# Banded attention inside a fused layer: 104-query blocks replaced by pairs of 32-query blocks, heads stacked on the partitions

### What is the reference?

```python
xn = _layernorm(x)                                   # x: (4, 4096, 1024)
q = (xn @ wq.T).reshape(B, L, 16, 64)                # rms-normed per head
k = (xn @ wk.T).reshape(B, L, 4, 64)                 # rms-normed per head
v = (xn @ wv.T).reshape(B, L, 4, 64)                 # head h uses key/value head h % 4
rel = pos[None, :] - pos[:, None]
masked = (rel > 0) | (rel < -16)                     # a query sees itself and 16 keys before it
bias = jnp.where(masked, -inf, slopes[h] * rel)
out = softmax(q @ k.T / 8 + bias) @ v
x + out @ wo.T + sigmoid(xr @ W_r.T) * (square(relu(xk @ W_k.T)) @ W_v.T)
```

### Which lines change?

A round is now a pair of 32-query blocks with all 16 heads; 8 rounds per tile. A block of 32 queries needs 48 keys. Four head groups lie on the partitions (4 x 32 queries), the other heads side by side in the free dimension. Each score product is a 64x32 tile of the array with 48 moving columns, 32 of them a round; a round has 4 transposes of 128x128 and 8 value products, each a 64x64 tile with 128 moving columns. The value transposes become 32 products with the identity per tile, in 64-column tiles. The masks shrink, both are loaded at the start, and both PSUM buffers are re-cut. Three steps of the next tile's layer norm move to other slots.

```diff
-QL = 104
-SUBTILES = [(0, 104), (104, 104), (208, 104), (312, 104), (416, 96)]
-NHALF = 2 * len(SUBTILES)
+QB = 32
+KB = 48
+NPAIR = TILE // (2 * QB)
...
-            SY.dma_start(out=mask[:, :], in_=c_mask0[:, :]).then_inc(d_mask, 16)
+            SY.dma_start(out=mask0[:, :], in_=c_mask0[:, :]).then_inc(d_mask, 16)
+            SY.dma_start(out=mask[:, :], in_=c_mask[:, :]).then_inc(d_mask, 16)
...
-                for c in range(4):
-                    for par in range(2):
-                        col = 128 * (4 * par + c)
-                        mm = T.matmul(psX[0:ql, col:col + kw], Q3[64 * par:64 * par + 64, 4 * hh + c, qo:qo + ql],
-                                      K3[64 * par:64 * par + 64, c % 2, qo:qo + kw], start=True, stop=True)
+                for sub in range(2):
+                    qo = 2 * QB * p + QB * sub
+                    for b in range(2):
+                        for g in range(4):
+                            for par in range(2):
+                                col = 512 * par + 128 * b + 64 * sub
+                                mm = T.matmul(psX[32 * g:32 * g + 32, col:col + KB],
+                                              Q3[64 * par:64 * par + 64, 2 * g + b, qo:qo + QB],
+                                              K3[64 * par:64 * par + 64, b, qo:qo + KB], start=True, stop=True,
+                                              tile_position=(64 * par, 32 * g))
...
-                for c in range(4):
-                    for par in range(2):
-                        col = 512 * (c % 2) + ql * (2 * par + c // 2)
-                        sl = 4 * par + c
-                        tr = T.transpose(psY[0:kw, col:col + ql], pbuf[n % 2][0:ql, kw * sl:kw * sl + kw],
-                                         ident[0:ql, 0:ql])
+                for kv in range(4):
+                    tr = T.transpose(psY[:, 128 * kv:128 * kv + 128], pbuf[p % 2][:, 128 * kv:128 * kv + 128],
+                                     ident[:, :])
...
                 for b in range(2):
-                    for par in range(2):
-                        mm = T.matmul(psZ[64 * par:64 * par + 64, 2 * ql * b:2 * ql * b + 2 * ql],
-                                      vbuf[0:kw, 256 * ss + 128 * b + 64 * par:256 * ss + 128 * b + 64 * par + 64],
-                                      ptbuf[0:kw, 4 * QL * b + 2 * ql * par:4 * QL * b + 2 * ql * par + 2 * ql],
-                                      start=True, stop=True)
+                    for sub in range(2):
+                        for par in range(2):
+                            out = psZ[64 * par:64 * par + 64, 512 * sub:512 * sub + 256].rearrange(
+                                "p (g b q) -> p g b q", g=4, b=2)[:, :, b, :]
+                            vc = 256 * p + 128 * b + 64 * par
+                            mm = T.matmul(out, vbuf[64 * sub:64 * sub + KB, vc:vc + 64],
+                                          ptbuf[64 * sub:64 * sub + KB, 256 * par + 128 * b:256 * par + 128 * b + 128],
+                                          start=True, stop=True, tile_position=(64 * sub, 64 * par))
...
-                        for gq, (qo, ql) in enumerate(SUBTILES):
-                            for c in range(2):
-                                dst = psX[0:ql + 16, 128 * c:128 * c + 128] if gq == 4 else \
-                                    psY[0:ql + 16, 256 * gq + 128 * c:256 * gq + 128 * c + 128]
-                                tr = T.transpose(dst, VT3[:, c, qo:qo + ql + 16], ident[:, :])
+                        for p in range(NPAIR):
+                            for b in range(2):
+                                col = 256 * (p % 4) + 128 * b
+                                for sub in range(2):
+                                    ko = 2 * QB * p + QB * sub
+                                    tr = T.matmul((psX, psZ)[p // 4][64 * sub:64 * sub + 64, col:col + 128],
+                                                  VT3[:, b, ko:ko + 64], ident[:, :], start=True, stop=True,
+                                                  tile_position=(0, 64 * sub))
...
-                    if 29 <= k <= 56 and (k - 29) % 3 == 0:
+                    if 29 <= k <= 50 and (k - 29) % 3 == 0:
                         qk(t, (k - 29) // 3)
...
-                if NHALF * t + n >= 2:
-                    V.wait_ge(t_tr, NHALF * t + n - 1)
-                V.tensor_tensor(p, psX.rearrange("q (h k) -> q h k", h=8)[0:ql, :, 0:kw], m, op=ALU.add)
+                if NPAIR * t + p >= 2:
+                    V.wait_ge(t_tr, NPAIR * t + p - 1)
+                V.tensor_tensor(P4, S4, m.rearrange("p (a s k) -> p a s k", a=2, k=KB), op=ALU.add)
...
-                        S.copy(ptbuf.rearrange("p (b t) -> p b t", b=2)[0:kw, :, 0:4 * ql],
-                               psY.rearrange("p (b t) -> p b t", b=2)[0:kw, :, 0:4 * ql]).then_inc(s_pt, 1)
+                        S.copy(ptbuf[:, :], psY[:, :]).then_inc(s_pt, 1)
```

More of the change, by code:

```diff
@@ L19 @@
 KW = TILE + HALO
-QL = 104
-SUBTILES = [(0, 104), (104, 104), (208, 104), (312, 104), (416, 96)]
-NHALF = 2 * len(SUBTILES)
+VW = TILE + 32
+QB = 32
+KB = 48
+NPAIR = TILE // (2 * QB)
 NEG = -1e30
@@ L41, in _mask @@
 def _mask(first):
-    kw = QL + 16
     sl = np.array([2.0 ** (-0.5 * (h + 1)) for h in range(NH)], dtype=np.float64)
[L44 to L51, removed]
+    m = np.full((4, QB, 2, 2, 2, KB), NEG, dtype=np.float64)
+    for g in range(4):
+        for par in range(2):
+            for b in range(2):
+                for i in range(QB):
+                    for sub in range(2):
+                        for j in range(i, i + 17):
+                            if first and sub == 0 and j < 16:
+                                continue
+                            m[g, i, par, b, sub, j] = sl[4 * g + 2 * b + par] * (j - i - 16)
+    return m.astype(np.float32).reshape(128, 8 * KB)
 def _consts():
@@ L78, in build_program @@
     c_ident = inp("c_ident", [128, 128])
-    c_mask0 = inp("c_mask0", [QL, NH * (QL + 16)])
-    c_mask = inp("c_mask", [QL, NH * (QL + 16)])
+    c_mask0 = inp("c_mask0", [128, 8 * KB])
+    c_mask = inp("c_mask", [128, 8 * KB])
     c_sel = inp("c_sel", [128, 96])
@@ L99, in build_program @@
     kbuf = sb("kbuf", [128, 2 * KW])
-    vtbuf = sb("vtbuf", [128, 2 * KW])
-    vbuf = sb("vbuf", [QL + 16, 5 * 256])
+    vtbuf = sb("vtbuf", [128, 2 * VW])
+    vbuf = sb("vbuf", [128, NPAIR * 256])
     s1buf = sb("s1buf", [128, 512])
@@ L106, in build_program @@
     aux = sb("aux", [128, 1024])
[L107 to L111, removed]
+    mask0 = sb("mask0", [128, 8 * KB])
+    mask = sb("mask", [128, 8 * KB])
+    pbuf = [sb("p0", [128, 512]), sb("p1", [128, 512])]
+    ptbuf = sb("ptbuf", [128, 512])
+    nmx = sb("nmx", [128, 8])
+    psum_l = sb("psum_l", [128, 16])
     ident = sb("ident", [128, 128])
@@ L129, in build_program @@
     psX = pm("psX", [128, 1024])
-    psY = pm("psY", [128, 1024])
-    psZ = pm("psZ", [128, 512])
+    psY = pm("psY", [128, 512])
+    psZ = pm("psZ", [128, 1024])
     EPS_LN = scal[:, 0:1]
@@ L145, in build_program @@
     K3 = chunks(kbuf, KW)
-    VT3 = chunks(vtbuf, KW)
+    VT3 = chunks(vtbuf, VW)
     T3D = [chunks(b, 256) for b in tbuf]
@@ L155, in build_program @@
     SRC = {"xn": XN, "xk": XK3, "xr": XR3, "ka": KA, "o": Q3}
+    BCAST = [psX[:, 0:512], psX[:, 512:1024], psY[:, 0:512], psZ[:, 512:1024]]
     stat = pbuf[0][:, 0:512]
@@ L332, in segment @@
                     elif j == J_O:
-                        T.wait_ge(s_o, NHALF * t + NHALF)
+                        T.wait_ge(s_o, NPAIR * t + NPAIR)
                     if bi > 0:
@@ L368, in segment, with qk @@
                 mm.then_inc(t_seg, 1)
[L370 to L373, removed]
+            def qk(t, p):
+                if p == 0:
                     T.wait_ge(v_app, 10 * t + 10)
                 else:
-                    T.wait_ge(v_sub, NHALF * t + n)
-                for c in range(4):
-                    for par in range(2):
-                        col = 128 * (4 * par + c)
-                        mm = T.matmul(psX[0:ql, col:col + kw], Q3[64 * par:64 * par + 64, 4 * hh + c, qo:qo + ql],
-                                      K3[64 * par:64 * par + 64, c % 2, qo:qo + kw], start=True, stop=True)
-                mm.then_inc(t_qk, 1)
@@ L397, in pv @@
[L397 to L402, removed]
[L403 to L408 removed]
+                    T.wait_ge(v_sub, NPAIR * t + p)
@@ new lines, in qk, with transposes, pv @@
+                mm.then_inc(t_qk, 1)
+            def transposes(t, p):
+                T.wait_ge(v_norm, NPAIR * t + p + 1)
+                T.wait_ge(s_pt, NPAIR * t + p)
+                for kv in range(4):
+                    tr = T.transpose(psY[:, 128 * kv:128 * kv + 128], pbuf[p % 2][:, 128 * kv:128 * kv + 128],
+                                     ident[:, :])
+                tr.then_inc(t_tr, 1)
+            def pv(t, p):
+                T.wait_ge(s_pt, NPAIR * t + p + 1)
```

(139 more changed lines are left out.)

18 lines of the change are left out of this document (3 added, 15 removed).

### What did one profiled run look like?

One profiled execution on the slowest core, in us unless ns is written; L12 is line 12 of the kernel. 1 busy time (PEld: TensorE's weight loads), 2 busy tenths in 40 slices (PEclk: granted clock), 3 DMA queues, 4 the chain that ended last, 5 costly groups with the idle time before them and its releaser, 6 DMA issues.

```text
span 1307.9 us, 17990 instructions; the slowest of 8 cores (1301.8 to 1307.9 us)
## 1 busy us (share of the span) xinstructions
PE 1253.1 (96%) x6522; PEld 1043.6 (80%) x6522; DVE 752.0 (57%) x774; ACT 292.2 (22%) x375; POOL 141.0 (11%) x84
## 2 busy tenths in 40 slices
PE   2799999999799999999999999999999999999997
PEld 2588788877688878888888878888888887888886
DVE  1854778888852247675844146776665225657431
ACT  1010235421001124541101113542100112344100
POOL 0000000034210000003420000002331000000241
PEclk9799999999899999999999999999999999999999
DMA  6264444363487443454469443335448443435331
GB/s 183 78 224 135 160 143 160 127 212 129 157 212 238 144 124 119 129 153 138 135 179 246 150 129 129 118 123 179 128 146 196 159 145 115 128 116 188 122 123 65
DMA packets 61519, 195.63 MB, mean 150 GB/s; under 512 B 7722, under 2 KB 8106, under 8 KB 61434
## 3 DMA queue, kind: packets, MB, share of 16 engines
q1 hardware_dynamic: 61434, 194.49, 48.6%
HBM read 163.01 MB, written 31.46 MB: 149 GB/s over the span
## 4 chain that ended last, share of the span: by engine, by line
PE 87%; DVE 6%; DVEq 3%; issue 1%; SPq 1%; ACT 1%; DMA 0%; POOLq 0%; ACTq 0%
PE psC L365 33%; PE psB L365 22%; PE psA L365 21%; PE psX L380 3%; PE psZ L405 2%; PE psY L393 2%; DVEq L684 2%; PE psZ L412 1%; PE psX L416 1%; DVE xnbuf L557 1%; SPq L216 1%; DVEq L634 1%; DVE p L548 1%; DVE p L637 0%; DMA knw<-c_knw 0%
## 5 line engine op out<-in xcount | busy, mean ns | idle before, releaser
L365 PE MATMUL psC<-t,ring 128*128 128x256 f32 x2112 | 483.6, 382 | 11.7 <-DVE u2buf L604 10.6
L365 PEld LDWEIGHTS psC<-t,ring 128*128 128x128 f32 x2112 | 398.4, 191 | 78.8 <-issue 25.9
L365 PE MATMUL psB<-t,ring 128*128 128x256 f32 x704 | 161.0, 382 | 0.0
L365 PE MATMUL psA<-xnbuf,ring 128*128 128x256 f32 x640 | 147.9, 384 | 5.6 <-DVE xnbuf L557 5.6
L365 PEld LDWEIGHTS psB<-t,ring 128*128 128x128 f32 x704 | 131.8, 190 | 25.7 <-issue 8.7
L365 PEld LDWEIGHTS psA<-xnbuf,ring 128*128 128x128 f32 x640 | 121.8, 192 | 25.4 <-issue 8.4
L921 POOL TENSOR_TENSOR rbuf<-rbuf,xrbuf 128x512 f32<-128x512 f32 x8 | 12.7, 1589 | 948.8 <-DVE rbuf L609 948.8
L797 ACT COPY s1buf<-psA 128x512 f32<-128x512 f32 x44 | 25.6, 581 | 398.8 <-PE psA L365 365.0
L616 DVE TENSOR_TENSOR c22buf<-s1buf,psC 128x512 f32<-128x512 f32 x44 | 30.3, 688 | 122.3 <-PE psC L365 121.5
L604 DVE TENSOR_TENSOR u2buf<-s1buf,psC 128x512 f32<-128x512 f32 x44 | 30.3, 688 | 94.0 <-PE psC L365 91.2
L365 PE MATMUL psB<-xnbuf,ring 128*128 128x256 f32 x320 | 72.3, 378 | 0.0
(11 more groups left out here) (148 smaller groups left out, 1411.8 us busy)
## 6 DMA issues: line engine op xcount, KB each, us to landing
ring<-w_raw SPq DMA_DIRECT2D x132, 512.0 KB, 3.9
ring<-w_sum SPq DMA_DIRECT2D x132, 512.0 KB, 3.3
w_sum<-ring SPq DMA_DIRECT2D x44, 512.0 KB, 3.4
xbuf<-xin SPq DMA_DIRECT2D x8, 1024.0 KB, 10.7
xrbuf<-xin SPq DMA_DIRECT2D x16, 512.0 KB, 10.0
yout<-rbuf SPq DMA_DIRECT2D x16, 512.0 KB, 9.7
aux<-w_raw SPq DMA_DIRECT2D x11, 512.0 KB, 5.7
mask<-c_mask SPq DMA_DIRECT2D x2, 780.0 KB
```

What stands on the lines that cost most here:

```text
L365: mm = T.matmul(bank[:, co, :], w[:, 256 * ch + 128 * co: 256 * ch + 128 * co + 128], mov[:, ch, :], start=(s in (0, 1, 4) and ch == 0 and ...
```

### What were the times without the change?

| | before |
|---|---|
| time, median of 3 runs (lowest to highest), us | 1336.07 (1310.56 to 1393.93) |
| the profiled execution's own time, us | 1309.44 |
| its span, us | 1307.9 |
| TensorE (PE) busy, us | 1253.1 (96%), 6,522 matmul records |
| VectorE (DVE) busy, us | 752.0 (57%) |
| ScalarE (ACT) busy, us | 292.2 (22%) |
| GpSimd (POOL) busy, us | 141.0 (11%) |
| chain of waits: share of PE, of DVE | 87%, 6% |

### What did the forecast say?

TensorE was taken to bound the kernel. Transposes -14, value products -7, scores 0, value transposes +9, gaps -5 and VectorE waits -4 gave -21 us, from a profiled 1309 to about 1290; forecast 1292 us, range 1264 to 1322.

### Did it help?

New time over old: 0.9596, so faster.

The changed kernel is faster: the ratio to the kernel before is 0.9596, with a 95% interval of 0.9554 to 0.9637, so about 53 us of 1,310.

A forecast was written before the change was run, and what follows sets the result against it.

The forecast's parts named there:

- TensorE bounds the kernel, its attention phases count in full: Whole kernel: TensorE is busy 96% of the span, so its attention time counts in full while VectorE's is hidden.
- Transposes, 14 us gained: Attention rounds: four transposes of 128 columns instead of eight of 104, 13 us in all against 27.
- the price of the value transposes: Value transposes, 64 records of 128 columns a tile: 3.3 us against about 1.1, 9 us more in all.
- its slow case: Small score and value tiles do not overlap: scores 23 us more, value products no gain, value transposes 18 us; about 1335 us.
- Scores, no gain: Attention rounds: 32 records of 48 columns at 40 ns each, 41 us in all against 40 before.
- Value products, 7 us gained: Attention rounds: 16 records of 128 columns instead of 8 of 208, 27 us in all against 34.
- Waits for VectorE, 4 us of 10.6 gained: TensorE's waits for VectorE's `u2buf`, 10.6 us: VectorE's shorter softmax passes save 4 us of the path.
- Gaps at phase starts, 5 us: Starts of attention phases on TensorE: eight fewer rounds save some 5 us of gaps.
- The strongest way to the other side: Score and value tiles do not overlap, small records keep the old pace or worse: about 1335 us; chance of over 2% slower 0.12.

### Why was the prediction right, and where its sum was too small?

The main cause of the outcome is TensorE's own time in the attention phases. The scores went from 39.6 to 24.2 us, the value products from 33.7 to 19.1, and the transposes of the probabilities from 27.5 to 13.1: 44.4 us less, of which dearer value transposes took back 9.8. The other 16.1 us came out of the product slots. That makes 50.7 of a 51.4 us shorter span, where the prediction had 21 us. It gave 1292 us, with a range of 1264 to 1322, and the measured median is 1271.46. That it lies in the range is partly luck: the profiled execution took 1258.09 us, below the range, and a change within 2% was given the highest chance, 0.52, while the kernel became 4.0% faster. The direction and the bound were right, the size was less than half.

- **"TensorE bounds the kernel, its attention phases count in full": right.** With the score products in an order that made them 35 us slower, the kernel grew by as much; with one that cost 10 us, by 11.
- **Transposes, 14 us gained: right**, 14.4. Four of 128 columns take 0.41 us where eight of 104 took 0.69. So was the price of the value transposes, 9 us said and 9.8 measured. (In its slow case the prediction put them at 18 us; its own 64 records of 104 ns a tile give 22 us, which changes that case little.)
- **Scores, no gain: the step that failed most.** They gained 15.4 us. I took 40 ns a record as a middle between the old 62 ns and a guess of 25, and counted 32 records a round. There are 32 products and so 64 records, and they need 0.76 us together, 12 ns each. At my 40 ns a round would have taken 2.6 us and the kernel would have lost 42 us, so the two errors partly hid each other. What the pace hangs on is the tiles of neighbours: the same 64 records took 1.85 us a round with four products in a row on one tile, 1.08 us alternating between two row halves, 0.81 us going round four column groups, and 0.76 us over all eight tiles. By the Trainium skill's "TensorEngine Tiling (Array Packing)", section "Instruction Overhead", each matmul has an overhead of about 60 cycles, 25 ns at 2.4 GHz. Paid one after another, that is an estimated 1.6 us for 64 records, twice what the trace has, or 0.8 us for 32 products. The trace decides against a cost paid one after another in either count: 32 records, 16 products' worth, started in the first 0.2 us, where 16 times 25 ns are an estimated 0.4 us. By "TensorE: Matmul & The Clock Gate", "Part 3: Packing small matmuls — row/col tiling" in the Trainium skill, tiles run at the same time with starts some 4 ns apart; the traces agree in kind, with starts 7 ns apart.
- **Value products, 7 us gained: right in direction, half the size,** 14.6 us. I took the middle between twofold and fourfold overlap. The trace has four records started in the first 0.1 us, where the kernel before had two. Another order of the value products, meant to leave only two side by side, changed next to nothing (0.61 us a round instead of 0.60), and still showed four starts. That four tiles instead of two make the gain is thus read from the starts; no run held the value products to two tiles.
- **Waits for VectorE, 4 us of 10.6 gained: too small, for the wrong reason.** I tied them to the shorter softmax. They fell by 11.2 us, and the cause is the schedule: with the next tile's layer-norm steps back in their old slots and the short softmax kept, there were 12.7 us of waits for `u2buf` (a sum by which VectorE empties TensorE's results) and the kernel took 1280.35 us. The scaling steps, 2.3 to 3.4 us each, stood ahead of that sum in VectorE's queue. With the steps in their new slots and VectorE's softmax passes padded to 1.24 us each, against 1.16 before the change, the kernel took 1265.24 us, so the shorter passes are worth about 7 us. The VectorE work of the two rounds a tile that are gone was not put back, so what its absence is worth is not shown.
- **What waits cost beside themselves** was not in the sum. After TensorE had waited 6.6 us in the kernel before, it worked on at the lower clock level for a while, and that slot took 2.1 us longer. Without the wait it did not happen.
- **Gaps at phase starts, 5 us: about right;** some 3 us remain for them after the waits and the clock are taken off. They were not tested by themselves.
- **The strongest way to the other side** (no overlap of small tiles, 1335 us) did not occur. Even the order with four products in a row on one tile stayed below the kernel before, at 1293.74 us.

### What carries over to other kernels?

When small matmuls are cut into array tiles, do not price them by record or by streamed columns; count how many different tiles stand next to each other in the program, and put a tile's products as far apart as possible. For the score products here the order alone was worth 35 us; for the value products, eight a round on four tiles, it was worth 0.4 us, so measure it. Where one engine bounds the kernel, also look at what stands in the queue of the engine that empties its results: moving a long step behind such a result can be worth nearly as much as a faster inner loop (13 us here, with the clock, beside 15 us for the scores), and a wait that lowers TensorE's clock costs more than its own length.

### What did the runs show of the hardware?

- The first eight records of 48 columns on different 64x32 tiles start 7 ns apart; on the same tile they follow each other after 42 ns. 64 of them took between 0.76 and 1.85 us, by order alone.
- Products that share their row half overlap too, if their column groups differ: 18 records started in 0.2 us, against 6 on one tile.
- Four value products in a row on only two tiles did not hold the other two tiles back: four records still started in the first 0.1 us. TensorE seems to pass over a product whose tile is busy.
- A transpose of 128 float32 columns steps at 109 ns and leaves one record; the same as a product with the identity in 64-column tiles leaves two, and two such tiles side by side, started together every 109 ns, only make up for the halved width. With 16 such pairs in place of ten transposes that is 32 steps instead of 10: 3.65 us a tile of tokens against 1.2.
- On the slowest cores, waits of TensorE of 2.3 (with VectorE padded), 3.2, 6.3 and 6.6 us brought the granted clock's lower level and 1.4 to 2.1 us more for the slot behind them; one of 2.7 us did not. The same wait differs from core to core: the one of 2.3 us lowered the clock on five of eight cores, those of 3.2 us at 11 of 16, those of 1.6 us at none of 16.
